# Low parts of a weight chunk in one VectorE operation of 2000 columns instead of four of 500

**Profile.** The page is one execution under the profiler, slowest core; times in us unless marked ns, Lnnn a source line. Parts: engine busy times, 40 slices in busy tenths (PEclk is TensorE's granted clock), DMA queues, the critical chain, the costliest instruction groups (busy, mean ns, idle before and its releaser), DMA issues.

```text
span 366.4 us, 4631 instructions
## 1 busy us (share of the span) xinstructions
PE 325.0 (89%) x1504; PEld 267.7 (73%) x1504; DVE 229.5 (63%) x403; ACT 196.0 (53%) x248; POOL 147.7 (40%) x144
## 2 busy tenths in 40 slices
PE   0898899997885199999879999889999999999996
PEld 0787788885564188887758888678888888888885
DVE  8989784497997896088975457940058855452000
ACT  1555611335734424556734375854399888775431
POOL 4777777776554437734677773000000000000000
PEclk9999999998999579999989999999999999999999
DMA  7999738999998639997799999476999999952222
GB/s 279 383 389 386 264 97 276 408 402 384 387 388 322 222 119 320 399 398 262 212 395 312 402 397 384 149 229 180 400 402 399 399 398 402 378 185 106 86 111 86
DMA packets 58149, 110.81 MB, mean 302 GB/s; under 512 B 8030, under 2 KB 51728, under 8 KB 58124
## 3 DMA queue, kind: packets, MB, share of 16 engines
q1 hardware_dynamic: 24892, 47.62, 34.9%
q10 hardware_dynamic: 22032, 39.18, 29.1%
q0 software_dynamic: 11200, 23.71, 19.1%
HBM read 97.88 MB, written 25.60 MB: 337 GB/s over the span
## 4 chain that ended last, share of the span: by engine, by line
PE 47%; DMA 30%; DVE 10%; SPq 6%; issue 3%; ACT 3%; DVEq 1%
DMA w_raw<-weight_dram 30%; PE out_ps L329 15%; PE out_ps L331 15%; PE out_ps L336 15%; SPq L212 6%; DVE w_lo L503 4%; DVE acc L563 3%; ACT w_hi L359 3%; PE user_ps L311 1%; DVEq L204 1%; DVE keys L466 1%; DVE mean L569 1%; PE out_ps L324 1%; DVE top L462 1%; DVE late L426 0%
## 5 line engine op out<-in xcount | busy, mean ns | idle before, releaser
L240 POOL DMA_INDIRECT rows<-table_dram,pick x140 | 147.5, 1053 | 77.8 <-DVE acc L563 36.5
L503 DVE TENSOR_TENSOR w_lo<-w_raw,w_hi 128x500 fp32r<-128x500 f32 x184 | 124.5, 678 | 71.7 <-ACT w_hi L359 65.4
L329 PE MATMUL out_ps<-w_hi,user_hi 128*128 128x500 f32 x400 | 158.1, 395 | 3.3 <-ACT out_ps L391 2.8
L331 PE MATMUL out_ps<-w_lo,user_hi 128*128 128x500 f32 x400 | 157.7, 394 | 0.0
L359 ACT ACTIVATE w_hi<-w_raw 128x2000 fp32r<-128x2000 f32 x46 | 86.0, 1870 | 50.3 <-DMA w_raw<-weight_dram 46.9
L336 PE MATMUL out_ps<-w_hi,user_lo 128*128 128x500 f32 x400 | 107.9, 392 | 0.2 <-DVE user_lo L519 0.2
L372 ACT ACTIVATE late<-out_ps 128x500 f32<-128x500 f32 x100 | 58.0, 580 | 86.6 <-PE out_ps L336 79.4
L329 PEld LDWEIGHTS out_ps<-w_hi,user_hi 128*128 128x128 f32 x400 | 76.4, 191 | 20.2 <-issue 4.4
L336 PEld LDWEIGHTS out_ps<-w_hi,user_lo 128*128 128x128 f32 x400 | 76.5, 192 | 16.3 <-DVE user_lo L519 0.6
L331 PEld LDWEIGHTS out_ps<-w_lo,user_hi 128*128 128x128 f32 x400 | 76.5, 191 | 15.4
L563 DVE SCALAR_TENSOR_TENSOR acc<-rows,weight,acc 128x512 f32<-128x512 f32 x99 | 69.9, 750 | 23.6 <-DMA rows<-table_dram,pick 23.6
(11 more groups left out here) (44 smaller groups left out, 43.7 us busy)
## 6 DMA issues: line engine op xcount, KB each, us to landing
w_raw<-weight_dram SPq DMA_DIRECT2D x46, 1000.0 KB, 17.4
logits_dram<-late ACTq DMA_DIRECT2D x100, 250.0 KB, 5.9
late<-bias_dram ACTq DMA_DIRECT2D x53, 250.0 KB, 7.4
rows<-table_dram,pick POOLq DMA_INDIRECT x140, 6.4
late<-ids_dram SPq DMA_DIRECT2D x1, 300.0 KB, 3.2
late<-ids_dram SPq DMA_DIRECT2D x1, 100.0 KB, 2.1
late<-bias_dram SPq DMA_DIRECT2D x2, 48.8 KB
```

What stands on the lines that cost most here:

```text
L240: pool.indirect_dma_start(rows[:, n % ROW_RING, :], None, table_dram, bass.IndirectOffsetOnAxis(pick[:, q, k:k + 1].bitcast(U32), 0), boun ...
L329: pe.matmul(out_ps[b], user_hi[:, q, k, :], w_hi[:, j, k, :], start=False, stop=False, skip_group_check=n in seeds)
L331: pe.matmul(out_ps[b], user_hi[:, q, k, :], w_lo[:, j, k, :], start=False, stop=False, skip_group_check=n in seeds)
L503: ins = dve.tensor_tensor(w_lo[:, j, k, :], w_raw[:, j, k, :], w_hi[:, j, k, :].bitcast(F32), ALU.subtract)
```

**Starting point.**

- time, median of 3 (lowest to highest): 367.06 us (366.31 to 367.62)
- profiled execution: time, span: 368.2 us, 366.4 us
- TensorE matmul busy: 325.0 us, 89%
- VectorE busy: 229.5 us, 63%
- ScalarE busy: 196.0 us, 53%
- low parts (L503), 184 operations: 124.5 us busy
- VectorE idle ahead of L503, until the high part was there: 65.4 us
- TensorE idle until the mean was made (L311 <- L569): 13.6 us in 3 waits, longest 10.2 us
- TensorE idle until low parts were made (L324 <- L503): 7.4 us in 6 waits
- TensorE busy, 246 to 290 us: 44.0 of 44.0 us
- granted clock, 127 to 147 us: 0.85 of full
- DMA moved: 110.81 MB, mean 302 GB/s

**Task.**

```python
valid = sequence_ids < emb_table.shape[0]          # ids (512, 200), emb_table (12500, 512)
safe_ids = jnp.where(valid, sequence_ids, 0)
seq_emb = emb_table[safe_ids] * valid[..., None]
denom = jnp.maximum(valid.sum(axis=1, keepdims=True), 1.0)
user_repr = seq_emb.sum(axis=1) / denom            # (512, 512)
logits = user_repr @ proj_w + proj_b               # proj_w (512, 12500), f32
```

**Modification.** For loads 9 to 45 `low` makes the low part of the whole chunk, 4 x 500 columns of each partition, in one subtraction and signals once. For loads 0 to 8 it keeps four subtractions of 500 columns, each of which waits for the one before it.

```diff
             def low(v):
                 j = v % RING
                 dve.wait_ge(w_hi_ready, v + 1)
+                if v >= RING:
+                    dve.tensor_tensor(w_lo[:, j], w_raw[:, j], w_hi[:, j].bitcast(F32), ALU.subtract
+                                      ).then_inc(w_lo_ready, 1)
+                    return
+
                 for k in range(depth):
                     if k > 0:
                         dve.wait_ge(w_lo_steps, (depth - 1) * v + k)
```

**Estimate beforehand.** Bounds: full DMA engines while tile 0's chunks load, then TensorE waiting for three means made by VectorE. Savings of 0.6, 1.2 and 1.2 us sum to 3.0, plus 0.4 us for low-part waits: 363.7 us, range 360.8 to 366.2.

**After the run.** The changed kernel took 364.09 us in the median of 13 runs (360.89 to 366.11), the kernel before 366.71 us (365.19 to 368.15). Of the kernel before there is one trace, and its 368.2 us are above the highest of the 13 times. So these two traces are 6.5 us apart, twice the gain, and what differs between them is more than the change made on average.

The account below looks back on a forecast made before the run.

Parts of the forecast that it names:

- The length of the operation: VectorE's low parts of loads 9 to 45: one subtraction of 2000 columns takes 2.20 us, saving 0.61 us per load.
- Little of VectorE's saving is on the path: Whole kernel: 37 loads save 22.6 us of VectorE, but only what brings a mean forward moves the end.
- Ahead of the first mean: Last low part waits for load 19, whose landing is set by bytes on full DMA engines: one saving, 0.6 us.
- TensorE's waits for low parts: TensorE's 7.4 us of waiting for low parts mostly turns into waiting for the mean: 0.4 us added.
- Ahead of the second and third mean: Two low parts follow the last landing before each mean, row additions straight behind them: 1.2 us each.
- The rival of the prediction: First mean: TensorE waits some 15 us, low clock costs 3 us, colliding gathers 2 us; 368.7 us, slower at 0.07.

**Why the prediction was right in its time, and where its sum was wrong.**

The time forecast was 363.7 us with 360.8 to 366.2; measured were 364.09 us. The main cause of the gain is not the one that the prediction summed up. The first mean is that of tile 1, the first for which TensorE stands; the second and third are those of tiles 2 and 3. Each time stands for the start of the addition that ends the mean.

**The main cause.** Most of the gain comes from the eleven low parts ahead of the first mean, and there from row gathers that GpSimd starts later, not from VectorE's shorter work. A subtraction of 2000 columns stretches a gather that begins during it from 1.00 us to as much as 3.05 us; among four subtractions of 500 columns it took at most 1.49 us. So fewer gather bytes pass through the full DMA engines ahead of the last weight load that the first mean stands behind: 5.66 MB instead of 6.75 in the first trace of the changed kernel, beside the same 11.26 MB of weights, and the load landed at 116.0 instead of 119.2 us. Three runs show it. With only the eleven low parts ahead of the first mean in one operation the kernel was 3.7 us faster (2.5 to 4.8). With a fill of PSUM ahead of each of these eleven, which brought VectorE back to 3.99 us for a load and two row additions against 4.05 us before, it was still 5.1 us faster (3.7 to 6.4). With no operation changed, and gathers held back by a semaphore instead, it was 2.9 us faster (2.1 to 3.8).

**The length of the operation** was estimated at 2.20 us and a saving of 0.61 us, from forms of 512 and 1024 columns. It took 2.24 us and saved 0.57 us. This step held.

**Little of VectorE's saving is on the path** held. The 37 low parts save 21 us of VectorE's time (37 times 0.57; 17 us of it busy time), and most of that turned into waiting: VectorE's idle time ahead of high parts rose from 65.4 to 80.5 us. The last stretch, from the third mean to the end, is TensorE's alone and took 123.9 to 124.4 us in every trace.

**Ahead of the first mean the step failed.** The prediction allowed 0.6 us for one low part, and for the whole kernel 0.4 us more for TensorE's waits for low parts, because it took the landing of the last load as fixed by bytes on full DMA engines. The 0.6 us are there: from that landing to the first mean it took 7.23 us before and 6.35 to 6.75 us in the five traced executions of the changed kernel. What the prediction put at nothing was the landing, which came 0.5 to 3.8 us earlier in them. That the bytes fix it was right; that they are the same bytes was not. Which bytes are ahead of the load depends on how quickly GpSimd starts gathers, and the longer instruction changed that. In five traced executions of the changed kernel the first mean came 1.4 to 4.5 us earlier than in the trace of the kernel before. In the slowest of them 6.75 MB of gathers had passed, as before the change, and 1.4 us was left, 0.9 us of it behind the landing.

**Ahead of the second and third mean the term was too large.** The prediction counted two low parts for each, 1.2 us and 1.2 us, as if both followed the last landing. In the trace of the kernel before the first of each two started at 170.50 and 229.14 us, ahead of the last high part's start, as ScalarE's timeline shows:

```profile
168.59 1.88 ACT L359 ACTIVATE w_hi<-w_raw 128x2000 fp32r<-128x2000 f32 x1 [1.91 <-DMA w_raw<-weight_dram]
172.50 1.88 ACT L359 ACTIVATE w_hi<-w_raw 128x2000 fp32r<-128x2000 f32 x1 [0.88 <-DMA w_raw<-weight_dram]
...
230.65 1.88 ACT L359 ACTIVATE w_hi<-w_raw 128x2000 fp32r<-128x2000 f32 x1 [0.39 <-DMA w_raw<-weight_dram]
```

The last high part was done at 172.50 + 1.88 = 174.38 us, and the last low part started at 174.55 us: only 0.17 us of the saving ahead of it could move it. Ahead of the third mean the last high part ended at 230.65 + 1.88 = 232.53 us and the low part started at 233.19 us, so there all 0.57 us could count. With the last low parts' own 0.57 us that is 0.74 and 1.14 us, 1.9 instead of 2.4. With only the low parts of loads 20 to 45 in one operation the kernel was 1.4 us faster (0.6 to 2.2), which holds 1.9 us and just misses 2.4. The traces agree on average only: the stretches from the first to the third mean took 113.1 to 116.1 us in the four traces with four operations there (mean 114.7) and 112.6 to 113.8 us in the seven with one (mean 113.4). Not all of that is the low parts' length. Ahead of the addition that ends the second mean VectorE stands for a time that the profile puts down to no wait for another engine: 1.09 to 1.68 us in the first four, 0.86 to 0.89 us in the other seven. No run tells why.

**The rival of the prediction** had TensorE wait 15 us for the first mean, the clock low for longer, and gathers that collide with loads. It did not come to that. The wait was 7.8 us in the first trace of the changed kernel and 11.0 us in the slowest one, against 10.2 us before; the granted clock was 0.70 instead of 0.77 from 110 to 127 us, but 0.95 instead of 0.85 from 127 to 147 us. The gathers did matter, with the opposite sign.

So it was luck that the forecast time came out near the measured one. With the low parts ahead of the first mean changed alone the gain was 3.7 us where the prediction had 0.6, and with those behind it changed alone it was 1.4 us where it had 2.4: the errors have opposite signs. They do not cancel by these sizes: the parts measured alone add up to 5.1 us, and only the whole, 3.3 us, is near the 3.4 us of the prediction.

**What stays open.** The two parts of the change measured alone, 3.7 and 1.4 us, add up to more than the 3.3 us of the whole, which measured again in the same rounds as the parts gained only 2.2 us (1.1 to 3.3). The changed kernel spreads from 360.9 to 366.1 us. The slowest traced execution, 364.40 us, owes its place to the first mean; none of those at 365 to 366 us was traced, so for them this is only argued. In the traces of the kernels with long operations only ahead of the first mean this mean came 2.5 us earlier, and 2.1 us with the fill, where the times gained 3.7 and 5.1 us. The rest lies behind it, where nothing was changed: the two stretches together took 114.5 us, and 113.1 us with the fill, against 116.1 us in the kernel before. With one trace of that kernel, of a long execution, it stays open what made this. The last weight load ahead of the first mean was also issued 0.8 us earlier in the first trace of the changed kernel (93.97 instead of 94.73 us), but the issue does not make its landing early: in the second trace it was issued at 95.26 us and landed 1.8 us earlier than before the change, and with the gathers held as well it was issued at 95.61 us and landed 4.0 us earlier.

**What to carry to other kernels.**

When DMA engines are full, ask which transfers stand ahead of the one that the path waits for, and who starts them: an engine that is late with transfers that nobody needs yet can be a gain, and a semaphore gives it on purpose (2.9 us here, and 5.4 us together with the change). When an operation gets longer, look at what the other engines run beside it, since its length can delay them even when its engine has time to spare. To price a shorter operation behind loads, compare its start with the end of the last thing it waits for; a start only 0.17 us behind that leaves room for only 0.17 us of what is saved further ahead.

**What the runs showed of the hardware.**

- A gather of GpSimd that begins during a VectorE subtraction of two SBUF inputs ends 0.87 us after it: 1.00 us alone, up to 1.49 us among four subtractions of 500 columns, 1.85 to 3.05 us under one of 2000 columns. It gets in between short instructions even when they follow one another at 0.71 us. Beside row additions with one wide SBUF input it took 0.99 to 1.01 us.
- Two gathers that began only 0.01 and 0.02 us after a subtraction of 2000 columns were done in 0.99 and 1.00 us, and these subtractions took 2.28 and 2.29 us instead of 2.24 (the changed kernel's execution of 364.40 us).
- Subtractions of 500 and 2000 columns took 678 and 2242 ns: 1.04 ns for each further column.
- A zero fill of 512 PSUM columns took 0.48 us, 0.39 us from its start to that of the next operation.
- With the DMA engines full, a weight load landed some 3 us earlier for each megabyte of gathers less that had passed by its landing: 3.2 us for 1.09 MB in the first trace of the changed kernel, 5.0 us for 1.65 MB with the gathers held by a semaphore, each beside 11.26 MB of weights.
